# Masks one chunk ahead of the low halves, exponentials two chunks ahead of the high halves, in an attention over a dense 0/1 adjacency

## The edit

The work stays the same: only the order in which ScalarE and VectorE issue it is changed, in the steps, in the first two units ahead of the steps, and in the last. In `dve_step` each mask now comes ahead of the low half of the chunk before it, the first mask of a unit stands in front of the last low half of the unit before, `sums_52` moves to the end of the step before, and `middle` comes after `attend` and the third mask. In `act_step` the exponentials run two chunks ahead of the high halves, also over the border of a unit. In the first units two differences may be made once four products are done, and the differences of unit 2 are made before the last mask of unit 1.

```diff
--- before.py
+++ after.py
@@ -708,23 +708,23 @@
 
                 n = 1 - m
                 exp_chunk(s + 1, n, 0, nth)
+                high_chunk(s, 2)
                 if not ramp:
+                    norm(s - 2, second)
                     low_m52(s)
-                    norm(s - 2, second)
                 high_chunk(s, 3)
                 if not ramp:
                     low_m67(s)
                 gates(s, m)
                 exp_chunk(s + 1, n, 1)
                 high_chunk(s + 1, 0)
+                exp_chunk(s + 1, n, 2)
                 low_m34(s + 1)
-                exp_chunk(s + 1, n, 2)
+                exp_chunk(s + 1, n, 3)
                 high_chunk(s + 1, 1)
                 sigmoid(s - 1)
                 gated(s, m)
                 low_m1(s + 1)
-                exp_chunk(s + 1, n, 3)
-                high_chunk(s + 1, 2)
 
             for sem, n in zip(("cast_act", "cast_dve"), casts_until(NSTRIP - 1)):
                 act.wait_ge(S[sem], n)
@@ -732,38 +732,43 @@
             low_m1(0)
             act.wait_ge(S["slb_ready"], 2)
             exp_chunk(0, 0, 0, first=True)
-            exp_chunk(0, 0, 1, first=True, behind={2: low_m52, 6: low_m67})
+            exp_chunk(0, 0, 1, first=True, behind={6: low_m52})
             act.wait_ge(S["acc_done"], T)
             for j in range(SLOTS):
                 act.wait_ge(codes_out[j], 32 * len(range(j, NQ, SLOTS)))
             high_chunk(0, 0, True)
+            low_m67(0)
             act.wait_ge(S["arg_ready"], 1)
             act.activation(rr[:], tb[:], ACT.Exp).then_inc(S["rr_ready"], 1)
+            high_chunk(0, 1, True)
             low_m34(1)
 
             exp_chunk(0, 0, 2, first=True)
             low_m1(1)
-            high_chunk(0, 1, True)
             for j in range(X1RING):
                 act.wait_ge(x1_out[j], 16 * T // X1RING)
             act.wait_ge(S["proj_done"], T)
             exp_chunk(0, 0, 3, first=True)
-            high_chunk(0, 2, True)
             gates(0, 0)
             gated(0, 0, first=True)
+            high_chunk(0, 2, True)
             high_chunk(0, 3, True)
-            exp_chunk(1, 1, 0, 1, behind={4: lambda u: low_m52(1)})
+            low_m52(1)
+            exp_chunk(1, 1, 0, 1)
+            exp_chunk(1, 1, 1)
             low_m67(1)
-            for c in range(1, NCH):
-                exp_chunk(1, 1, c)
-                high_chunk(1, c - 1)
+            high_chunk(1, 0)
+            exp_chunk(1, 1, 2)
+            high_chunk(1, 1)
+            exp_chunk(1, 1, 3)
             act_step(1, 1, 2, ramp=True)
             act_step(2, 0, 2, second=True)
             with act.Fori(1, NPAN // 2 - 1) as k:
                 act_step(k * 2 + 1, 1, k + 2)
                 act_step(k * 2 + 2, 0, k + 2)
+            high_chunk(NPAN - 1, 2)
+            norm(NPAN - 3)
             low_m52(NPAN - 1)
-            norm(NPAN - 3)
             high_chunk(NPAN - 1, 3)
             low_m67(NPAN - 1)
             gates(NPAN - 1, 1)
@@ -1078,9 +1083,9 @@
                 dve.scalar_tensor_tensor(out=em[:, c, 1], in0=ec[:, c % ER], scalar=MU / EDGE_VAL, in1=em[:, c, 0],
                                          op0=ALU.mult, op1=ALU.subtract).then_inc(S["elow_ready"], 1)
 
-            def some_differences(u, slot, ops):
-
-                gate(dve, S["prod_done"], u * NPROD, "passed_dve")
+            def some_differences(u, slot, ops, done=NPROD):
+
+                gate(dve, S["prod_done"], (u - 1) * NPROD + done, "passed_dve")
                 for op in ops:
                     difference(slot, op).then_inc(S["diff_ready"], 1)
 
@@ -1189,60 +1194,60 @@
                 st.sync()
                 dve.tensor_scalar(one(VE2), two(MV2, 2)[:, e, 1:2], EPS, None, ALU.add).then_inc(S["ystat_ready"], 1)
 
-            def dve_step(s, m, nth, second=False):
+            def dve_step(s, m, nth, ramp=False):
 
                 n = 1 - m
-                if not second:
-                    sums_52(s)
-                    low_chunk(s, 3)
+                gate(dve, panel_in[n], nth * 16, "passed_dve")
+                mask_chunk(s + 1, n, 0)
+                low_chunk(s, 3)
+                if not ramp:
                     sums_67(s)
-                else:
-                    low_chunk(s, 3)
-                gate(dve, panel_in[n], nth * 16, "passed_dve")
-                some_differences(s + 1, n, DIFF_ORDER)
-                mask_chunk(s + 1, n, 0)
+                    some_differences(s + 1, n, DIFF_ORDER)
+                mask_chunk(s + 1, n, 1)
                 low_chunk(s + 1, 0)
-                mask_chunk(s + 1, n, 1)
+                attend(s - 1, n, ramp)
+                mask_chunk(s + 1, n, 2)
                 middle(s + 1)
-                attend(s - 1, n, second)
                 low_chunk(s + 1, 1)
-                mask_chunk(s + 1, n, 2)
                 middle_m1(s + 1)
                 statistics(s - 1)
+                mask_chunk(s + 1, n, 3)
                 low_chunk(s + 1, 2)
-                mask_chunk(s + 1, n, 3)
+                sums_52(s + 1)
 
             middle(0)
             middle_m1(0)
             row_factors()
+            dve.wait_ge(panel_in[1], 16)
+            some_differences(1, 1, DIFF_ORDER[0:2], done=4)
+            mask_chunk(0, 0, 0)
             for i in range(2):
                 dve.wait_ge(h_out[i], 16 * (T - 2) // 2)
             sums_52(0, first=True)
-            mask_chunk(0, 0, 0)
+            mask_chunk(0, 0, 1)
             sums_67(0)
-            dve.wait_ge(panel_in[1], 16)
-            some_differences(1, 1, DIFF_ORDER[0:2])
             low_chunk(0, 0)
-            mask_chunk(0, 0, 1)
             some_differences(1, 1, DIFF_ORDER[2:])
             middle(1)
             low_chunk(0, 1)
             mask_chunk(0, 0, 2)
+            mask_chunk(0, 0, 3)
+            low_chunk(0, 2)
             middle_m1(1)
             denominators()
-            mask_chunk(0, 0, 3)
-            low_chunk(0, 2)
             low_chunk(0, 3)
+            mask_chunk(1, 1, 0)
             sums_52(1)
             sums_67(1)
-            mask_chunk(1, 1, 0)
+            mask_chunk(1, 1, 1)
             low_chunk(1, 0)
-            mask_chunk(1, 1, 1)
+            mask_chunk(1, 1, 2)
             low_chunk(1, 1)
-            mask_chunk(1, 1, 2)
+            dve.wait_ge(panel_in[0], 32)
+            some_differences(2, 0, DIFF_ORDER)
+            mask_chunk(1, 1, 3)
             low_chunk(1, 2)
-            mask_chunk(1, 1, 3)
-            dve_step(1, 1, 2, second=True)
+            dve_step(1, 1, 2, ramp=True)
             dve_step(2, 0, 2)
             n0, per_pair = st.n, 2 * 11
             with dve.Fori(1, NPAN // 2 - 1) as k:
@@ -1251,7 +1256,6 @@
                 dve_step(k * 2 + 2, 0, k + 2)
                 assert st.n - n0 == per_pair, st.n - n0
             st.n, st.base = n0 + (NPAN // 2 - 2) * per_pair, 0
-            sums_52(NPAN - 1)
             low_chunk(NPAN - 1, 3)
             sums_67(NPAN - 1)
             attend(NPAN - 2, 0)
```

## The computation

```python
deg = max(sum(adj != 0, -1), 1)
x = layernorm(x + relu((rsqrt(deg) * (adj + I) * rsqrt(deg) @ x + x) @ W0 + b0))   # first layer
attn_a = sigmoid(concat([adj @ x, x]) @ Wa.T + ba)      # attn_b likewise with Wb, bb
attn_b = ...
h = x @ W_sa
scores = (h @ a_l)[:, None] + (h @ a_r)[None, :]
e = where(adj != 0, exp(-leaky_relu(scores, 0.01)), 0)
x_a = (e / (sum(e, 1) + 1e-5)) @ h                      # attention
x_b = adj @ (x @ W_gcnb) + b_gcnb
x = layernorm(x + sigmoid(attn_a * x_a + attn_b * x_b)) # second layer
```

## Baseline

| what | number |
|---|---|
| median of three runs | 913.29 us |
| profiled execution, and its span | 912.75 us, 911.0 us |
| busy share of TensorE, VectorE, ScalarE, GpSimd | 95%, 72%, 65%, 22% |
| mean of one mask (L1071), one low half (L1078) | 2283 ns, 2291 ns |
| mean of one high half (L645), one exponential (L636; 8 in a chunk) | 1904 ns, 496 ns |
| VectorE idle ahead of its low halves, ended by L645 | 77.7 us of 64 |
| ScalarE idle ahead of its high halves, ended by L1071 | 100.7 us of 64 |
| granted TensorE clock, mean | 0.984 of full speed |

### One profiled run, no edit

How to read it: one execution, slowest core, us unless ns; L and a number is a source line. 1 busy time by engine, 2 the same in 40 slices (tenths; PEclk the granted TensorE clock), 3 DMA queues, 4 the chain that set the end, 5 groups by cost and what they waited for, 6 DMA issues and landing times.

```text
span 911.0 us, 20479 instructions
## 1 busy us (share of the span) xinstructions
PE 863.7 (95%) x7573; PEld 756.6 (83%) x7573; DVE 658.2 (72%) x1145; ACT 588.9 (65%) x1245; POOL 196.6 (22%) x217
## 2 busy tenths in 40 slices
PE   8969999999999997978999999999999999999996
PEld 7757788888888885867888888888888888888885
DVE  5776565555556456868788788788788788788784
ACT  4744565655655437777686686686686686686662
POOL 1022343343343230100210210210210210210211
PEclk9999999999999998998999999999999999999998
DMA  9868899999999442101210211211211201201001
GB/s 317 307 220 322 316 344 351 372 313 329 375 309 354 150 151 85 54 13 42 76 53 25 75 33 42 75 30 45 75 30 45 75 26 49 75 27 48 24 24 36
DMA packets 67691, 130.02 MB, mean 143 GB/s; under 512 B 6545, under 2 KB 30129, under 8 KB 63153
## 3 DMA queue, kind: packets, MB, share of 16 engines
q1 hardware_dynamic: 58704, 120.87, 37.8%
q10 hardware_dynamic: 8928, 8.38, 2.8%
HBM read 99.87 MB, written 29.36 MB: 142 GB/s over the span
## 4 chain that ended last, share of the span: by engine, by line
DVE 30%; PE 29%; issue 18%; ACT 9%; POOL 7%; DMA 3%; SPq 1%; DVEq 1%; ACTq 1%; POOLq 0%
PE ps L1305 22%; DVE ec L1071 12%; ACT em L645 7%; DVE dd L934 6%; PE ps L1340 5%; POOL sc L459 4%; DVE em L1078 2%; PE ps L1393 2%; POOL sc L463 2%; DMA strip<-in_adj_dram 2%; DMA xs<-in_x_dram 1%; DVE sg L1152 1%; DVE sg L1143 1%; DVE sc L1156 1%; DVE s L1121 1%
## 5 line engine op out<-in xcount | busy, mean ns | idle before, releaser
L1439 PE MATMUL ps<-fb,em 128*128 128x257 f16 x3072 | 347.9, 273 | 1.4 <-issue 0.8
L1439 PEld LDWEIGHTS ps<-fb,em 128*128 128x128 f16 x3072 | 300.4, 98 | 39.2 <-issue 1.1
L1305 PE MATMUL ps<-y,codes 128*128 128x257 f16 x2048 | 240.8, 275 | 3.3 <-DVE y L837 3.3
L1305 PEld LDWEIGHTS ps<-y,codes 128*128 128x128 fp8e4 x2048 | 201.8, 99 | 31.7 <-DVE y L837 3.7
L636 ACT ACTIVATE ec<-slb,nsb 128x256 f32<-128x256 f32 x512 | 211.3, 496 | 0.2 <-DVE slb L1042 0.2
L1078 DVE SCALAR_TENSOR_TENSOR em<-ec,em 128x2048 f16<-128x2048 f32 x64 | 146.6, 2291 | 78.0 <-ACT em L645 77.7
L645 ACT ACTIVATE em<-ec 128x2048 f16<-128x2048 f32 x64 | 121.8, 1904 | 100.7 <-DVE ec L1071 100.7
L1071 DVE SCALAR_TENSOR_TENSOR ec<-ec,pan 128x2048 f32<-128x2048 f32 x64 | 146.1, 2283 | 0.0
L459 POOL TENSOR_TENSOR sc<-sc,sc 128x2 f32<-128x2 f32 x15 | 37.5, 2502 | 321.6 <-DVE sc L1161 321.6
L1393 PE MATMUL ps<-zz,dd 128*128 128x256 f16 x768 | 92.2, 278 | 7.4 <-DVE dd L934 7.4
L1393 PEld LDWEIGHTS ps<-zz,dd 128*128 128x128 fp8e4 x768 | 76.4, 100 | 18.1 <-issue 7.9
(11 more groups left out here) (147 smaller groups left out, 804.4 us busy)
## 6 DMA issues: line engine op xcount, KB each, us to landing
strip<-in_adj_dram SPq DMA_DIRECT2D x128, 512.0 KB, 7.0
a_scratch<-codes SPq DMA_DIRECT2D x16, 1024.0 KB, 9.6
pan<-a_scratch SPq DMA_DIRECT2D x16, 1024.0 KB, 6.1
x_scratch<-x ACTq DMA_DIRECT2D x32, 128.0 KB, 5.4
x1r<-x_scratch SPq DMA_DIRECT2D x16, 256.0 KB, 2.8
h_scratch<-hst ACTq DMA_DIRECT2D x30, 136.0 KB, 5.2
out_dram<-ot SPq DMA_DIRECT2D x15, 256.0 KB, 2.2
fb<-h_scratch SPq DMA_DIRECT2D x3, 1088.0 KB, 8.6
```

Of the source, the lines that this page charges most:

```text
L1305: mm = pe.matmul(ACC(n), codes[:, qq % SLOTS, h, jb, e * P:(e + 1) * P].bitcast(F8), y[:, jb, part, 0:YC], start=(jb == 0 and part == 0), ...
L1439: mm = pe.matmul(PH(2 * m + e)[:, 0:HC], em[:, c, e_part, i, e * P:(e + 1) * P], fb[:, jb, h_part, 0:HC], start=(jb == 0 and e_part + h_pa ...
```

## Expected

The prediction took TensorE to bound the kernel from 380 us on; 9 to 11 us from 13 units, 9 us in the ramp and about 1.5 us at the end made 20 to 21 us less: 892.5 us, between 886 and 900.

## On the chip

New time over old: 0.9735, so faster.

The changed kernel takes 888.31 us (887.60 to 890.65), against 913.10 us for the kernel before on the same chip: a ratio of 0.9735, with a 95% interval of 0.972 to 0.975. The profiled execution took 887.6 us, its span is 885.8 us (before 911.0).

What follows compares the result with a forecast made beforehand.

Steps and rivals of the forecast that it cites:

- The first step: From 380 us on, TensorE bounds the kernel; VectorE's lateness makes its only gaps of weight, 9.5 us in 14 waits.
- 9 to 11 us: Steady units: 13 units times 0.7 to 0.85 us, the wait for `middle` and the pipeline's refill behind it.
- VectorE's idle time ahead of the low halves: Steps: with masks a chunk ahead, VectorE does the next mask while ScalarE makes the high half, so this idle time goes.
- Sums and differences: Steps: they follow closely on M7 of the unit before, some 5 us earlier; `middle` done several us before M2.
- the same serial chain: First units: it delays the differences of unit 2, so TensorE waits 6.4 us, then runs at a granted 0.66.
- A new wait of about 1.5 us: Unit 1: a new wait for `middle`, about 1.5 us, taken off the gain in the ramp.
- The term: Ramp: 6.4 us wait, about 2 us reduced clock, about 2 us small waits, less about 1.5 us; in all 9 us.
- The end: End of the kernel: about 1.5 us less, since the last low half and the last rows come earlier.
- The strongest way to a slower kernel: Sums and differences not earlier, `middle` 3.7 us later in 13 units: 48 us, time about 950 us; slower: chance 0.03.

## Review

### Why the prediction was right, and which of its steps were not

The main cause. The change shortened the loop that VectorE, ScalarE and GpSimd close among themselves, so that TensorE sets the pace. Before, a unit took 34.31 us although TensorE had 33.45 us of work in it: between 560 and 600 us the chain of waits ran through masks, `middle`, statistics, GpSimd, `norm`, the last high half, sums and differences, and through no matmul. After, a unit takes 33.45 us, TensorE is busy for all of it, and the chain there is TensorE alone. That is 11.1 us over 13 units. That TensorE only followed the loop is shown by the kernel before with `middle`, for which TensorE waits, moved 4.7 us later: it took 923.6 us, where 4.7 us more in every unit would have made 978 us. The new order also shortened units 0 and 1 by 10.1 us, where a wait of 6.4 us and 2.4 us of lowered clock stood, and the end by 2.4 us. The forecast was 892.5 us in a range of 886 to 900; the kernel takes 888.31 us.

- The first step said that TensorE bounds the kernel and that VectorE's lateness makes its only gaps of weight. Wrong for the steady units of the kernel before. TensorE was the busiest engine (33.62 of 34.34 us in one unit, against 28.47 for VectorE), but it followed the loop. No single engine fills the loop, it also holds waits of one engine for another: VectorE was put at about 30 us in a unit and ScalarE at about 26, they measure 28.5 and 25.4, against a loop of 34.3. The size of the gain came out right all the same, and that is not to the credit of this step: TensorE's gap is the difference between the loop and its own work whichever of the two sets the pace, and the change removed all of it. 9 to 11 us were forecast and 11.1 measured.
- `middle`, which reads the PSUM banks that M2 and M5 want, was said to come late because each low half waits for its own mask and high half. True, but only part of the loop. With nothing changed but `norm` (which waits for GpSimd) moved behind the last high half, the kernel took 899.0 us and its units 33.45 us, masks not ahead at all. With nothing changed but masks and exponentials ahead in the steps it took 898.1 us and its units also 33.45 us. The loop had only 0.86 us too much, and either move takes off at least that; their gains do not add. VectorE's idle time ahead of the low halves was to go; 22.8 of 77.7 us are left, and TensorE loses nothing by them, as ScalarE's high halves now wait for TensorE (59.1 us).
- Sums and differences were to come some 5 us earlier, and `middle` to be done several us before M2 wants its banks. Right: the differences start 4.3 us after the unit's first attention matmul and not 10.0 (581.84 less 571.86), and `middle` ends 6 us before M2. But the steady units did not need it: with masks and exponentials ahead, and sums and `middle` in their old places among the other operations, `middle` also came in time, and the units took 33.45 us.
- In the first units the same serial chain of mask, high half and low half was said to delay the differences of unit 2. Right. With only the differences of unit 2 moved ahead and masks as before the kernel took 912.4 us, its 6.4 us wait replaced by one of 9.4 us for `middle`. With the full change but those differences put back it took 890.3 us. So the earlier differences are worth about 2 us and the rest of the new order carries the first units; that it is the masks ahead in it is argued from VectorE's rows (6.7 us a chunk, 2.2 us of it idle, with masks as before, and 4.4 us with masks ahead), as masks ahead by themselves were not tried there. A new wait of about 1.5 us for `middle` of unit 2 was forecast; it measures 1.61 us. The term was 9 us in the sum and measures 10.1 us.
- The end was put at 1.5 us and measures 2.4 us. Before, VectorE waited until 902.53 us for the last rows of the residual input, while TensorE's last matmul ended at 902.58 us; after, that wait is over at 874.03 us and the last matmul ends at 878.96 us, so the final rows are finished at once. This needs no masks ahead: with only `norm` moved, and even with only `middle` moved later, the end took the same 28.1 us. It is short whenever the other engines are far enough ahead of TensorE. The other 1.6 us between the spans lie ahead of the changed code, and were in no term.
- The strongest way to a slower kernel was mispriced. It said that a `middle` that comes 3.7 us later would cost this in every unit, 48 us. With `middle` moved 4.7 us later in the old order the kernel took 923.6 us, 11 us more than before: TensorE falls behind once, by 4.7 us of waiting and 1.3 us of slower matmuls, and then pays only what the loop itself grew, 0.6 us a unit; the end came 2.4 us shorter. The failed step is the same as in the first point.

The Trainium skill, in "Perfetto Trace Analysis", section "Identifying the Most-Contended Engine", says to take the engine with the highest occupancy (TensorE by its weight loads) as the most contended and to optimize it first. Here TensorE led by that measure too (weight loads 29.68 us of a unit of 34.34, VectorE 28.47), and yet one call moved on ScalarE, `norm` behind the last high half, took 1.5% off the time; in this case the measurement decides for the chain of waits. The next section of that page, "Optimization Strategy", says to look at the gaps of the contended engine and at what blocks it there; followed all around the loop, and not only to the first releaser, that agrees with what the runs show.

### What to carry to other kernels

When the busiest engine has one small gap per iteration, follow the chain once around an iteration: if it never passes through that engine, the other engines close a loop of their own, its length is the period, and moving an operation inside it shifts the busy engine once, and each iteration then pays only what the loop itself grew. Shorten the loop by any means until it is below the busy engine's work, and stop there: the second means adds nothing. In a start-up, moving the operation that is waited for can merely move the wait, when the serial chain behind it stays, as it did here.

### What was not expected of the hardware

- A tiny GpSimd operation took several times longer beside VectorE's low half. In the kernel before, the one on 128x2 elements (L459) took 2.63 us in the unit around 570 us, while VectorE ran a low half, and 0.70 us at 896.36 us, when VectorE ran only small operations. This operation and the GpSimd step behind it (L463) stood in the closed loop. The timeline of that kernel:

```profile
570.08 2.29 DVE L1078 SCALAR_TENSOR_TENSOR em<-ec,em 128x2048 f16<-128x2048 f32 x1
570.30 2.63 POOL L459 TENSOR_TENSOR sc<-sc,sc 128x2 f32<-128x2 f32 x1 [20.98 <-DVE sc L1161]
...
896.36 0.70 POOL L459 TENSOR_TENSOR sc<-sc,sc 128x2 f32<-128x2 f32 x1 [4.39 <-DVE sc L1161]
```

The Trainium skill, in "SBUF — State Buffer", section "Summary: rules for kernel authors", says that a VectorE operation with two SBUF inputs and a GpSimd operation that reads SBUF block each other fully, whichever issued second waiting for the first. The rows agree: the GpSimd operation issued at 570.30 us ends at 572.93 us, just behind the low half at 572.37 us. No run moved GpSimd's steps away from the masks, so what that would be worth is open.

- The granted clock after short waits. In the changed kernel a wait of 1.61 us before M2 of unit 2 left the clock at 1.00 (2.4 GHz), and M2 and M5 took 3.71 us. With the differences of unit 2 put back, a wait of 1.98 us there, with one of 0.71 us some 10 us before it, was followed by 5.37 us for the same matmuls and a mean grant of 0.83 in that stretch, part of it at the lower level of 1.2 GHz. That about 1 us more of waiting in all came with 1.7 us of slower matmuls was not expected. Both are single profiles.
